# Order of scores and products with V in one group of heads, and the place of the ball's scales

**Profile.** The page is one execution under the profiler, slowest core; times in us unless marked ns, Lnnn a source line. Parts: engine busy times, 40 slices in busy tenths (PEclk is TensorE's granted clock), DMA queues, the critical chain, the costliest instruction groups (busy, mean ns, idle before and its releaser), DMA issues. The chain is left out here.

```text
span 1674.9 us, 12901 instructions
## 1 busy us (share of the span) xinstructions
PE 1097.2 (66%) x3638; PEld 478.0 (29%) x3638; DVE 1299.8 (78%) x2234; ACT 1149.0 (69%) x876; POOL 472.3 (28%) x460
## 2 busy tenths in 40 slices
PE   2245556666657766776676657665218988889897
PEld 1001112222223222222222222223114453454544
DVE  5887779899889899899989977834776868878611
ACT  1499989899999999999999999982103333233221
POOL 3224223214114114212411310101553534524400
PEclk8566676667666766666676667676658989999999
DMA  1678897887889779878897888670000000000000
GB/s 42 163 160 198 176 185 170 187 178 161 184 177 189 159 174 190 182 155 177 181 188 152 189 182 179 138 183 0 0 0 1 0 0 13 0 13 0 1 13 13
DMA packets 107077, 194.96 MB, mean 116 GB/s; under 512 B 74080, under 2 KB 85088, under 8 KB 86496
## 3 DMA queue, kind: packets, MB, share of 16 engines
q0 software_dynamic: 18432, 134.23, 39.2%
q1 hardware_dynamic: 88544, 59.55, 15.3%
HBM read 40.39 MB, written 2.36 MB: 26 GB/s over the span
## 5 line engine op out<-in xcount | busy, mean ns | idle before, releaser
L1348 DVE SCALAR_TENSOR_TENSOR u<-scores,u 128x1024 f32<-128x1024 f32 x256 | 301.2, 1218 | 60.6 <-PE scores L442 58.1
L454 PE MATMUL bc_pv<-w,v_group 128*9 128x512 f32 x1024 | 265.8, 668 | 56.4 <-ACT w L807 56.4
L1329 DVE TENSOR_SCALAR u<-recip_q_bc,recip_k 128x512 f32<-128x512 f32 x512 | 218.5, 489 | 37.1 <-DMA v<-u 31.0
L442 PE MATMUL scores<-op_qk 64*128 64x512 bf16 x512 | 184.2, 479 | 95.0 <-DVE u L1348 84.8
L807 ACT ACTIVATE w<-w,curvature_sb 128x2048 f32<-128x2048 f32 x128 | 245.8, 1991 | 0.4
L801 ACT ACTIVATE w<-v 128x2048 f32<-128x2048 f32 x128 | 234.9, 1899 | 1.2 <-DMA v<-u 0.8
L676 PE MATMUL scores<-u,qk_rows 128*128 128x512 f32 x512 | 221.5, 594 | 0.0
L1069 POOL DMA_DIRECT2D v<-u x128 | 113.1, 902 | 295.0 <-ACT u L782 223.1
L1357 DVE SCALAR_TENSOR_TENSOR v<-u 128x2048 f32<-128x2048 f32 x64 | 155.9, 2440 | 0.0
L785 ACT ACTIVATE v<-v 128x2048 f32<-128x2048 f32 x64 | 120.2, 1900 | 32.2 <-DVE v L1357 32.2
L676 PEld LDWEIGHTS scores<-u,qk_rows 128*128 128x128 f32 x512 | 97.9, 191 | 124.3 <-issue 122.7
(11 more groups left out here) (268 smaller groups left out, 1892.0 us busy)
## 6 DMA issues: line engine op xcount, KB each, us to landing
v<-u POOLq DMA_DIRECT2D x128, 1024.0 KB, 10.4
recip_q_bc<-recip_q_rows SPq DMA_DIRECT2D x32, 1024.0 KB, 5.4
op_qk<-qk_rows SPq DMA_TRANSPOSE x128, 4.7
qk_rows<-in_h SPq DMA_DIRECT2D x2, 1024.0 KB
out_x<-x_res SPq DMA_DIRECT2D x8, 256.0 KB, 2.2
x_in<-in_x SPq DMA_DIRECT2D x24, 64.0 KB, 3.4
qk_rows<-in_w SPq DMA_DIRECT2D x3, 256.0 KB
u<-in_x SPq DMA_DIRECT2D x8, 64.0 KB, 2.1
```

The costliest lines, as they stand in the source:

```text
L442: ins = nc.tensor.matmul(SC[half][:, c, :], OP[64 * e:64 * e + 64, p, 1, kt * P:(kt + 1) * P], OP[64 * e:64 * e + 64, p, 0, :], start=True ...
L454: ins = nc.tensor.matmul(BCPV[32 * j:32 * j + HD + 1, :], VG[:, kt, j, :], W[:, j, kt * SEQ:(kt + 1) * SEQ], start=(kt == 0), stop=(kt == ...
L1329: ins = nc.vector.tensor_scalar(U[:, j, kt * SEQ:(kt + 1) * SEQ], RAS[:, j, :], rb, 1.0 / EPS, ALU.mult, ALU.min)
L1348: nc.vector.scalar_tensor_tensor(u, SC[half][:].rearrange("p a b -> p (a b)"), 0.0, u, ALU.max, ALU.mult).then_inc(S["u_done"], 1)
```

**Timings so far.**

- time, median of 3: 1677.26 us (1677.23 to 1680.08)
- profiled execution: its time, its span: 1676.69 us, 1674.9 us
- VectorE (DVE) busy: 1299.8 us, 78%
- ScalarE (ACT) busy: 1149.0 us, 69%
- TensorE matmuls (PE) busy: 1097.2 us, 66%
- VectorE idle ahead of L1348, for scores of L442: 58.1 us
- ScalarE idle ahead of its L801 table loads, for the product with V: 39.1 us

**Task.**

```python
# layer 0, attention: 8 sequences of 512 tokens, 16 heads of 8
q, k, v = (project(_shape(query @ W.T + b)) for W, b in ...)
#   project(x) = x * tanh(sqrt_c * |x|) / (sqrt_c * |x| + EPS)     ("the ball")
q = q * sigmoid(radial_weights)
dist2 = |q|^2 + |k|^2 - 2 q.k
denom = max((1 - |q|^2) * (1 - |k|^2), EPS)
dist = arccosh(max(1 + 2 * dist2 / denom, 1 + EPS)) / (sqrt_c + EPS)
attn = softmax(-dist / sqrt(8)) ;  out = attn @ v
out = out @ Wo.T + bo + query @ Wb.T + bb
# then LayerNorm, a gated FFN, LayerNorm; and layer 1 (attention over the batch, FFN)
```

**Modification.** In every group 3 TensorE makes the scores of head 1 ahead of the first product with V, instead of behind it. The first four VectorE operations of `project_to_ball` (with the factor `RAD2`) become `ball_scales`, and that is called in group 0, behind `finish_silu`, instead of at the head of `project_to_ball` in group 1. Nothing else moves.

```diff
@@ TensorE, body
+                if has(1) and g == 3:
+                    scores(i + 1, 1)
                 if has(-1):
                     weigh(i - 1, 0)
-                if has(1):
+                if has(1) and g != 3:
                     scores(i + 1, 1)
                 if has(-1):
                     weigh(i - 1, 1)
@@ VectorE
-            def project_to_ball(b, before):
+            def ball_scales(b):
 
                 base = [b * 7]
...
                 link(nc.vector.tensor_tensor(q, q, RAD2.rearrange("p (h e) -> p h e", e=2).unsqueeze(2).to_broadcast([P, NH // 2, QT, 2]),
                                              ALU.mult))
+
+            def project_to_ball(b, before):
+
                 need(dve, "split_chain", b * 7)
...
@@ VectorE, prologue
                 norm_newton(0)
+                ball_scales(0)
                 project_to_ball(0, None)
@@ VectorE, body
                 if has(-6):
                     finish_silu(i - 6)
+                if g == 0 and pre:
+                    ball_scales(b)
                 if has(1):
                     front(2)
                     head_u(i + 1, 2)
```

**Predicted.** No engine alone was taken as the limit: ScalarE, VectorE, TensorE and the accumulating DMA hand the chain on once per group. Gains of 2 and 1.5 us sum to 3.5; 1677.3 less 3.5 is 1673.8 us, range 1667.5 to 1680.5.

**Effect.** New time over old: 1.0334, so slower.

The changed kernel takes 1729.89 us (median of 4, 1727.64 to 1745.64) against 1677.24 us: 1.0334 times as long, with a 95% interval of 1.0271 to 1.0397. That is 52.7 us slower; 1673.8 us was forecast. The profiled execution spans 1727.9 us.

A forecast was written before the change was run, and what follows sets the result against it.

The forecast's parts named there:

- The scores of head 1 ahead of the first product with V: Group 3: of VectorE's 3.85 us wait about 0.3 us is gained, the rest moves to head 2; seven times, 2 us.
- The scales in group 0: About 2.4 us more VectorE work delays group 0's last roots by 1.8 us, absorbed by waits in group 1.
- The scales out of group 1: VectorE's second evacuation in group 1 comes at most 0.7 us sooner; 0.2 us counted, seven times: 1.5 us.
- The way to a slower kernel that was named: Group 3's later logarithms delay head 0's roots 1 us and its DMA; 0.8 us in seven sequences, 1683 us; slower: 0.17.

**Why the prediction was wrong.**

Main cause of the 52.7 us: in the second group of each of five sequences (the five groups 1), single 8 KB packets of the accumulating DMA that VectorE waits for stalled for 4 to 15 us, because that DMA now began while two DMA transposes were in flight. VectorE's wait for it in these five groups rose from 2.9 to 53.4 us (from 31.0 to 85.6 us in all).

How the change brought that about: the four scale operations (2.3 us) were put ahead of VectorE's last reads of `recip_q_bc` in group 0. Those reads release the 1 MB load of the next `recip_q_bc`, and two transposes follow it in the same queue. The accumulating DMA of head 0 (the sum) is released by ScalarE's roots of head 0, which were not delayed. The distance between the two issues shrank from 3.88 to 1.54 us, and when the sum began, 410 to 480 of the 1024 transpose packets were still to come instead of 8 to 53. The runs bear this out. With the scales moved and the scores in their old order the kernel took 1734.65 us. With no compute moved and only the load held back in the kernel before, it took 1724.36 us. With the scales in the same group but behind the last reads, the distance stayed 3.88 us, nothing stalled, and the kernel took 1682.35 us. With the transposes sent behind the sums (1706.66 us), or the sum of head 0 behind the transposes (1699.45 us), no packet stalled in these groups; both edits add waits of their own, so neither comes back to 1677 us.

Point by point:

- The scores of head 1 ahead of the first product with V: it was said that of VectorE's 3.85 us wait only 0.3 us would be won, since TensorE has the same work ahead of head 2's scores. That mechanism was right: the wait turned up at head 2 (3.56 us), and ScalarE waited 4.06 instead of 1.90 us for the product. Only the 2 us counted for it were not there; alone, this part measured 1.0009 of the time before (0.9993 to 1.0025).
- The scales in group 0: it was said that they delay the last roots by 1.8 us and that this is absorbed, as group 1 begins with VectorE waiting 1.61 us for the DMA. This is the step that failed. The size of the delay was about right: in the group shown, the last accumulating DMA was issued 9.48 us behind the first in place of 7.35 us, 2.1 us later. But the step took the landing of head 0's DMA as fixed and asked only whether VectorE would be in time for it. What else VectorE releases when it is 2.3 us later, the load and the transposes, was put at nothing without being followed, and these collided with the very DMA: where 1.61 us of waiting stood, 14.79 us stand now. Whether the 2.1 us by themselves are absorbed, no run shows alone.
- The scales out of group 1: 0.7 us sooner per group, 0.2 us counted. With the collision kept away (the scales behind the last reads, the scores' order changed too) the kernel took 1.0020 of the time before (1.0000 to 1.0039), so neither move has a gain that can be measured.
- The way to a slower kernel that was named, head 0's DMA landing later by 0.8 us because group 3's logarithms start later, was the right wait for the wrong reason: with only the scores' order changed the time stayed the same, while the stall cost some 10 us in each of five groups (50.5 us together).

The Trainium skill, "DMA: Bandwidth & Descriptors", section "Queues, rings and completion order", says that each DMA engine goes round between its queues packet by packet. The trace agrees in part: in the second of the five stalled groups, 12 to 15 transpose packets and about as many 8 KB packets started in most half microseconds. Taking turns would explain a delay by another packet's time (0.63 us for one of 8 KB here), and not a packet that lasts 14.7 us. The same page's "Rules for kernel authors", in its row on transposes that corrupt each other's data, says that a transpose next to ordinary DMAs "needs nothing". That is about right data, and no run here bears against it; in time, a transpose beside an accumulating DMA was not free here (53.4 us of waiting where 2.9 us stood).

Left open: what inside a DMA engine holds the packet. Overlap is not enough: with the load held back, three sums that started ahead of most transpose packets did not stall, and two that started further among them did. Nor can it be told for certain where it will. In the second group of the whole kernel, sums that started with 711 and 787 of the 1024 packets left did not stall; of three that started ahead of all of them, one did not stall and two had stalled packets later on (up to 11.1 and 13.8 us). So a start amid the transposes accounts for the five groups, and is not the only way to a stall.

**What to carry to other kernels.**

Before delaying work on an engine with slack, list what its next instructions release, the loads above all, and look at what those will run beside; slack in VectorE's own waits says nothing about them. Watch the distance between the issues of DMAs that share engines: in this kernel 3.88 us was fine and 1.54 us cost some 10 us a time. It is a sign and not the cause: with the load held back, 1.48 us was fine in three groups, where the sum began ahead of most of the transposes. When a DMA's time to landing doubles with its bytes unchanged, look at the longest packet and not at the bandwidth, and try reordering the transfers before anything else.

**What was not expected of the hardware.**

- A single 8 KB packet of an accumulating DMA, 0.63 us as a rule, took up to 14.7 us in the changed kernel when its DMA began amid two DMA transposes (15.6 us with only the load held back); one to ten such packets, out of 128, held up the whole transfer (head 0: 5.7 to 7.9 us before, 9.1 to 20.8 us after), and with it the three sums queued behind it (in the group shown, 25.0 to 30.2 us from issue to landing, 9.7 to 16.4 before).
- Where in the transposes the sum begins decides much, but not all. In the five groups of all traces, nothing stalled with 8 to 53 of the 1024 transpose packets left at its start, nor with 847 to 900 left; with 298 to 499 left it did, in each of twelve cases. In the kernel's second group, 711 and 787 left did not stall; with all 1024 left, two of three had stalled packets.
- A load of 1 MB that was still in flight for 1.1 to 1.2 us when the sum began hardly lengthened it: head 0 took 6.0 to 6.1 us, against 5.5 to 6.2 us where the sum began behind the load and the transposes.
